# Second cross attention: scores of four heads side by side in four banks, one bank for all other uses

### What does this kernel compute?

```python
q = (query @ W_q).reshape(b, s, H, 2 * DH).transpose(0, 2, 1, 3)
k = (key @ W_k).reshape(b, s, H, 2 * DH).transpose(0, 2, 1, 3)
v = (value @ W_v).reshape(b, s, H, DH).transpose(0, 2, 1, 3)
q1, q2 = (q[..., :DH], q[..., DH:])
k1, k2 = (k[..., :DH], k[..., DH:])
s1 = jnp.einsum('bhqd,bhkd->bhqk', q1, k1) * SCALE + attn_mask
s2 = jnp.einsum('bhqd,bhkd->bhqk', q2, k2) * SCALE + attn_mask
attn = jax.nn.softmax(s1, axis=-1) - lam * jax.nn.softmax(s2, axis=-1)
out = jnp.einsum('bhqk,bhkd->bhqd', attn, v)
rms = jnp.sqrt(jnp.mean(out * out, axis=-1, keepdims=True) + EPS)
out = out / rms * rms_scale * (1.0 - LAMBDA_INIT)
return out.transpose(0, 2, 1, 3).reshape(b, s, H * DH) @ W_o
```

### What does the change do?

The scores of ticks T and T+1 are now issued together at every even tick, by four row groups of 32 rows, into four banks; TensorE waits there until all reductions of tick T-1 are done. The order of pairs within four ticks changes so that ticks T and T+1 hold the same half of four heads; the mask tiles and the indices of the weighted sum follow. The fourth bank comes from the two misc banks, of which one is left: each use waits until the one before it is evicted. The use v moves from tick 4 to tick 3 of sixteen, proj from 12 to 13.

```diff
-        s_bank, t_bank = [sc.ps(f"scores{i}") for i in range(3)], [sc.ps(f"turned{i}") for i in range(2)]
-        av_bank, misc = sc.ps("av"), [sc.ps(f"misc{i}") for i in range(2)]
+        s_bank, t_bank = [sc.ps(f"scores{i}") for i in range(4)], [sc.ps(f"turned{i}") for i in range(2)]
+        av_bank, misc = sc.ps("av"), sc.ps("misc")
...
-            for kind, t0, slot in (("xT", -15, 0), ("cT", -14, 0), ("v", -12, 0), ("q0", -11, 0), ("k0", -9, 0), ("q1", -7, 0), ("k1", -5, 0),
-                                   ("back0", 8, 1), ("back1", 12, 1), ("back2", 16, 1), ("back3", 20, 1), ("turn", 26, 0), ("proj", 28, 0)):
+            for kind, t0, slot in (("xT", -15, 0), ("cT", -14, 0), ("v", -13, 0), ("q0", -11, 0), ("k0", -9, 0), ("q1", -7, 0), ("k1", -5, 0),
+                                   ("back0", 8, 1), ("back1", 12, 1), ("back2", 16, 1), ("back3", 20, 1), ("turn", 26, 0), ("proj", 29, 0)):
...
         def evicted(eng, kind, s):
-            n = at[kind, s]
-            eng.wait_ge(s_free[n % 2], n // 2 + 1)
+            eng.wait_ge(s_free, at[kind, s] + 1)
 
         def heads_of(p):
 
-            return p % PT // 4, 2 * (p % 4 // 2), p % 2
+            return p % PT // 4, 2 * (p % 2), p % 4 // 2
+
+        def masks_of(p):
+
+            return 2 * (p // 4) + p % 2
...
-                            sp.wait_ge(s_ttr, 8 * (g - 3))
+                            sp.wait_ge(s_ttr, 4 * (4 * (g // 2 - 2) + 2 + g % 2 + 1))
...
             def use(kind, s, n):
-                bank = misc[n % 2]
-                if n >= 2:
-                    pe.wait_ge(s_free[n % 2], n // 2)
+                bank = misc
+                if n >= 1:
+                    pe.wait_ge(s_free, n)
...
-                if 0 <= T < NP:
-                    s, (b, a0, j) = T // PT, heads_of(T)
+                if T % 2 == 0 and 0 <= T < NP:
+                    s, b = T // PT, heads_of(T)[0]
                     evicted(pe, f"q{b // 2}", s)
                     evicted(pe, f"k{b // 2}", s)
-                    if T >= 1:
-                        pe.wait_ge(s_ttr, 4 * T - 2)
+                    if T >= 2:
+                        pe.wait_ge(s_ttr, 4 * T)
                     for t in range(NT):
-                        for i in range(2):
-                            r = 32 * (a0 + i)
-                            ins = nc.tensor.matmul(s_bank[(2 * T + i) % 3][:, t * S:(t + 1) * S], QT[r:r + 32, s % 2, b, t * P:(t + 1) * P],
-                                                   KM[r:r + 32, s % 2, j, b, :], start=True, stop=True)
-                            if t == NT - 1:
-                                ins.then_inc(s_sc, 1)
+                        for p in (T, T + 1):
+                            _, a0, j = heads_of(p)
+                            for i in range(2):
+                                r = 32 * (a0 + i)
+                                ins = nc.tensor.matmul(s_bank[(2 * p + i) % 4][:, t * S:(t + 1) * S], QT[r:r + 32, s % 2, b, t * P:(t + 1) * P],
+                                                       KM[r:r + 32, s % 2, j, b, :], start=True, stop=True)
+                                if t == NT - 1:
+                                    ins.then_inc(s_sc, 1)
...
-                                w = (2 * (4 * m + 2 * (a // 2) + j) + a % 2) % 16
+                                w = (2 * (4 * m + 2 * j + a // 2) + a % 2) % 16
```

More of the change, by code:

```diff
@@ L2335, in cross_attention_1 @@
         L = Norms(nc, sc)
-        s_bank, t_bank = [sc.ps(f"scores{i}") for i in range(3)], [sc.ps(f"turned{i}") for i in range(2)]
-        av_bank, misc = sc.ps("av"), [sc.ps(f"misc{i}") for i in range(2)]
[L2338 to L2341, removed]
+        s_bank, t_bank = [sc.ps(f"scores{i}") for i in range(4)], [sc.ps(f"turned{i}") for i in range(2)]
+        av_bank, misc = sc.ps("av"), sc.ps("misc")
+        (s_set, s_sc, s_ttr, s_max, s_exp, s_tr, s_av, s_copy, s_rec, s_rl, s_part, s_o, s_sq, s_ms, s_mse, s_rr, s_on, s_fill, s_y, s_free) = (
+            sc.sem(n) for n in "set sc ttr max exp tr av copy rec rl part o sq ms mse rr on fill y free".split())
+        s_x, s_c, s_mask, s_st, s_wT = ([sc.sem(f"{n}{i}") for i in range(k)] for n, k in (
+            ("x", 4), ("c", 2), ("mask", 4), ("st", 2), ("wT", 2)))
         uses, at = {}, {}
         for T in range(-16, NP + 14):
-            for kind, t0, slot in (("xT", -15, 0), ("cT", -14, 0), ("v", -12, 0), ("q0", -11, 0), ("k0", -9, 0), ("q1", -7, 0), ("k1", -5, 0),
-                                   ("back0", 8, 1), ("back1", 12, 1), ("back2", 16, 1), ("back3", 20, 1), ("turn", 26, 0), ("proj", 28, 0)):
+            for kind, t0, slot in (("xT", -15, 0), ("cT", -14, 0), ("v", -13, 0), ("q0", -11, 0), ("k0", -9, 0), ("q1", -7, 0), ("k1", -5, 0),
+                                   ("back0", 8, 1), ("back1", 12, 1), ("back2", 16, 1), ("back3", 20, 1), ("turn", 26, 0), ("proj", 29, 0)):
                 if (T - t0) % PT == 0 and 0 <= (T - t0) // PT < NB:
@@ L2529, in use @@
                         act.wait_ge(s_fill, at["proj", s - 1] + 1)
-                    nc.scalar.copy({"xT": xT, "cT": cT, "turn": oT2}[kind][:, :, :], two).then_inc(s_free[n % 2], 1)
+                    nc.scalar.copy({"xT": xT, "cT": cT, "turn": oT2}[kind][:, :, :], two).then_inc(s_free, 1)
                 elif kind in ("q0", "q1"):
@@ L2535, in use @@
                         act.wait_ge(s_sc, 32 * (s - 2) + 16 * g + 16)
-                    nc.scalar.activation(QT[:, s % 2, 2 * g:2 * g + 2, :], two, ACT.Copy, scale=DH ** -0.5).then_inc(s_free[n % 2], 1)
+                    nc.scalar.activation(QT[:, s % 2, 2 * g:2 * g + 2, :], two, ACT.Copy, scale=DH ** -0.5).then_inc(s_free, 1)
                 elif kind in ("k0", "k1"):
@@ L2543, in use @@
                         ins = nc.scalar.activation(KM[:, s % 2, j, 2 * g:2 * g + 2, :], two, ACT.Identity, scale=half[:, j:j + 1])
-                    ins.then_inc(s_free[n % 2], 1)
+                    ins.then_inc(s_free, 1)
             for T in ticks:
@@ L2579, in use @@
                     nc.vector.tensor_copy(vp[:, s % 3, :, :, 0:DH], bank[:, :].rearrange("p (t h d) -> p t h d", t=NT, h=H))\
-                        .then_inc(s_free[n % 2], 1)
+                        .then_inc(s_free, 1)
                 elif kind[:4] == "back":
@@ L2596, in use @@
                                             rs[:, m % 2, :, :, :].rearrange("p t j a -> p (t j a)").unsqueeze(2).broadcast_to([P, 16, DH]),
-                                            ALU.mult).then_inc(s_free[n % 2], 1)
-                    dve.wait_ge(s_free[n % 2], n // 2 + 1)
+                                            ALU.mult).then_inc(s_free, 1)
+                    dve.wait_ge(s_free, n + 1)
                     nc.vector.engine_nop().then_inc(s_part, 1)
@@ L2604, in use @@
                     nc.vector.tensor_tensor(z[:, s % 2, :, :], x[:, s % 4, :, :], bank[:, :].rearrange("p (t n) -> p t n", t=NT),
-                                            ALU.add).then_inc(s_free[n % 2], 1)
+                                            ALU.add).then_inc(s_free, 1)
                     evicted(dve, "proj", s)
@@ L2617, in vector @@
                 if 0 <= T < NP:
-                    g = T // 2
+                    g = masks_of(T)
                     dve.wait_ge(s_mask[g % 4], 32 * (g // 4 + 1))
@@ L2627, in vector @@
                         for t in range(NT):
-                            nc.vector.tensor_tensor_reduce(out=E[:, n % 6, t, :], in0=s_bank[n % 3][:, t * S:(t + 1) * S], in1=mask[:, g % 4, i, t, :],
+                            nc.vector.tensor_tensor_reduce(out=E[:, n % 6, t, :], in0=s_bank[n % 4][:, t * S:(t + 1) * S], in1=mask[:, g % 4, i, t, :],
                                                            scale=1.0, scalar=-3.0e38, op0=ALU.add, op1=ALU.max,
```

### Where does the old version spend its time?

The page is one execution under the profiler, slowest core; times in us unless marked ns, Lnnn a source line. Parts: engine busy times, 40 slices in busy tenths (PEclk is TensorE's granted clock), DMA queues, the critical chain, the costliest instruction groups (busy, mean ns, idle before and its releaser), DMA issues. The chain is left out here.

```text
span 5690.8 us, 113130 instructions
## 1 busy us (share of the span) xinstructions
PE 4883.2 (86%) x38113; PEld 3663.6 (64%) x38113; DVE 2957.1 (52%) x12817; ACT 2929.3 (51%) x6767; POOL 1850.3 (33%) x2230
## 2 busy tenths in 40 slices
PE   5899999996995999993899999879999985888794
PEld 3677777775553777772677777757776763455563
DVE  3766666673563344442244444447777772445224
ACT  1867777772663333330455555447777762444233
POOL 1666666663121344443122221102222220111343
PEclk6999999997997999996899999979999996999897
DMA  1000000000012111111588888622222222000224
GB/s 28 3 7 9 9 9 9 7 3 26 29 36 50 38 34 34 34 32 36 137 194 192 194 191 192 154 86 86 86 92 86 88 62 85 23 28 30 59 63 134
DMA packets 648520, 383.53 MB, mean 67 GB/s; under 512 B 276195, under 2 KB 633995, under 8 KB 647696
## 3 DMA queue, kind: packets, MB, share of 16 engines
q1 hardware_dynamic: 639088, 359.47, 24.6%
q0 software_dynamic: 8864, 16.83, 1.0%
HBM read 236.79 MB, written 141.19 MB: 66 GB/s over the span
## 5 line engine op out<-in xcount | busy, mean ns | idle before, releaser
L2559 ACT ACTIVATE xa_E<-xa_E,xa_neg_max 128x256 f32<-128x256 f32 x1024 | 436.8, 501 | 61.4 <-DVE xa_neg_max L2632 61.4
L2628 DVE CUSTOM_DVE_ANT_0 xa_E<-xa_scores,xa_mask 128x256 f32<-128x256 f32 x1024 | 373.1, 420 | 83.0 <-PE xa_scores L2493 83.0
L663 ACT ACTIVATE sa_probs<-sa_scores,sa_minus_top 128x64 f32<-128x64 f32 x1536 | 386.2, 342 | 0.2
L2145 ACT ACTIVATE sa_E<-sa_E,sa_top 128x256 f32<-128x256 f32 x512 | 218.3, 497 | 273.0 <-DVE sa_top L2215 273.0
L461 POOL TENSOR_TENSOR sa_kept<-sa_probs,sa_chosen 128x512 f32<-128x512 f32 x192 | 244.1, 1271 | 213.1 <-ACT sa_probs L663 203.4
L2481 PE MATMUL xa_turned<-xa_ident,xa_E 128*128 128x128 f32 x2048 | 293.2, 279 | 23.3 <-DVE xa_wT L2615 10.5
L1477 POOL TENSOR_TENSOR ff_act<-ff_act,ff_masks 128x512 f32<-128x512 f32 x128 | 162.2, 1267 | 452.8 <-DVE ff_act L1645 443.0
L1638 DVE TENSOR_TENSOR ff_gate_up_second<-ff_gate_up_first,ff_change 128x512 f32<-128x512 f32 x128 | 88.0, 687 | 410.0 <-PE ff_change L1534 344.3
L763 DVE MATCH_REPLACE8 sa_chosen<-sa_top,sa_scores 128x64 f32<-128x64 f32 x1536 | 300.8, 208 | 0.3 <-issue 0.2
L2493 PE MATMUL xa_scores<-xa_KM,xa_QT 32*128 32x256 f32 x2048 | 291.1, 401 | 2.1 <-DVE xa_max L2628 1.1
L2481 PEld LDWEIGHTS xa_turned<-xa_ident,xa_E 128*128 128x128 f32 x2048 | 226.1, 141 | 100.2 <-ACT xa_E L2559 74.9
(11 more groups left out here) (532 smaller groups left out, 13537.3 us busy)
## 6 DMA issues: line engine op xcount, KB each, us to landing
xa_mask<-in_mask_Bx16xSxS_ff_dram SPq DMA_DIRECT2D x256, 256.0 KB, 3.0
rpe_q_rows<-sa_rows_out SPq DMA_DIRECT2D x64, 512.0 KB, 3.8
rpe_k_rows<-sa_rows_out SPq DMA_DIRECT2D x64, 512.0 KB, 5.6
sa_sums<-rpe_sums SPq DMA_DIRECT2D x64, 512.0 KB, 4.9
sa_bq<-rpe_q_rows SPq DMA_DIRECT2D x192, 94.0 KB, 4.2
sa_bk<-rpe_k_rows SPq DMA_DIRECT2D x192, 94.0 KB, 4.2
rpe_sums<-sa_E SPq DMA_DIRECT2D x384, 47.0 KB, 2.1
ff_x<-act SPq DMA_DIRECT2D x48, 256.0 KB, 3.6
```

The lines of the kernel that those rows point to most:

```text
L663: ins = nc.scalar.activation(e[:, n % 2, k * NK:(k + 1) * NK], sS[:, n % 3, k * NK:(k + 1) * NK], ACT.Exp, bias=nb[:, n % 2, k:k + 1], sca ...
L2145: ins = nc.scalar.activation(E[:, 4 * (m % 2) + a, t, :], E[:, 4 * (m % 2) + a, t, :], ACT.Exp, bias=top[:, m % 2, a, t:t + 1])
L2559: ins = nc.scalar.activation(e, e, ACT.Exp, bias=ntop[:, n % 4, i, t:t + 1], scale=1.0)
L2628: nc.vector.tensor_tensor_reduce(out=E[:, n % 6, t, :], in0=s_bank[n % 3][:, t * S:(t + 1) * S], in1=mask[:, g % 4, i, t, :], scale=1.0, s ...
```

### How long did it take before?

| what | value |
|---|---|
| median of 3 runs | 5675.16 us (5672.81 to 5675.53) |
| the profiled execution's own time | 5692.5 us |
| its span in the profile | 5690.8 us |
| its granted TensorE clock, mean | 0.922 of full speed |
| score matmuls of the stage, first to last start | 3760.6 to 4675.4 us |
| TensorE busy over the span (PE) | 4883.2 us (86%) |
| VectorE (DVE), ScalarE (ACT) busy over the span | 2957.1 us (52%), 2929.3 us (51%) |

### What did the forecast say?

TensorE sets the pace before; afterwards round trips over the four banks and the single other bank hold it. Eight pairs sum to 54.9 us, plus 0.5 for signals 55.4 against 57.2, 29 us over sixteen: 5645 us, range 5600 to 5675.

### What happened to the run time?

New time over old: 0.9888, so faster.

The median fell from 5675.34 to 5614.46 us, by 60.9 us: a ratio of 0.9888 with a 95% interval from 0.9871 to 0.9905. In the profiled executions the stage's score matmuls span 3768.9 to 4616.9 us, 848.0 us, where they spanned 914.8 before.

What follows compares the result with a forecast made beforehand.

Steps and rivals of the forecast that it cites:

- 1.8 us a sequence: Second cross attention: a sequence was to take 55.4 us against 57.2, 1.8 less, 29 us over sixteen; chance of faster 0.72.
- TensorE sets the pace and loses 8.5 us of work a sequence: Second cross attention: TensorE busy 889.70 of 915 us; each pair of ticks loses 1.06 us, 136 us in all.
- Most of this comes back as waits: Refilling four banks was to take 5.3 us from scores to scores, 6.3 with evicted averages; the single bank delays projections.
- The averages leave the bank about 4.1 us after the scores, so three pairs take 6.95 us: Pairs with a projection behind averages: projection 1.83 and transposes 0.97 follow the eviction; TensorE has only 5.5 of work.
- The four reductions and the negation: On VectorE, from its first reduction, which starts 1.30 us after the scores: some 1.8 us.
- 0.5 us for signals: Added per sequence to the eight pairs' 54.9 us, giving 55.4.
- The eight pairs: All pairs of ticks of one sequence, summing to 54.9 us before signals were added.
- the other five: Pairs with the weighted sum at 7.3, 7.3, 6.7 and 6.5 us, and the pair without projection at 6.3.
- 57.2 us a sequence before: Starting value for the second cross attention: 915 us in all, 3.57 us a tick.
- Slower, if the round trips cost more: Round trips 0.3 us more in every pair, averages' eviction slipping further: 58 us a sequence, or 5688 us; chance 0.14.

### Why the direction was right and the size too small

The main cause of the measured 60.9 us is that four row groups of TensorE compute scores side by side. With the changed schedule kept and the heads of a batch chosen so that two row groups work, the kernel took 5673.2 us, 0.9992 of the kernel before (0.9978 to 1.0005). A batch of two pairs then took 1.93 us instead of 1.07, and a sequence 56.78 us instead of 53.37: 3.41 of the 4.40 us by which the change had shortened it. The Trainium skill, "TensorE: Matmul & The Clock Gate", Part 3, says that matmuls on distinct row groups run concurrently; the trace agrees: four instructions run in the first 0.1 us of a batch, two with two row groups.

The forecast had 1.8 us a sequence and 29 us in all, less than half of what came. Its mechanism held, work saved on TensorE and a good part of it returned as waits; what failed are terms of its sum:

- *TensorE sets the pace and loses 8.5 us of work a sequence.* Right: its busy time fell from 56.37 to 47.41 us, 8.96 less.
- *Most of this comes back as waits, because four banks are refilled only when all have been read, and because one bank serves all other uses.* Right in kind: TensorE's idle time rose from 1.40 to 5.96 us a sequence, so 4.56 of 8.96 us came back, where 6.7 of 8.5 had been forecast. Four waits for the averages to leave the bank make 3.61 of it. With the averages moved to another bank, the pairs of 6.64 us became 6.11, and were then ended by VectorE's reductions; with the eviction also moved out of that round trip, they fell further, to 5.35 and 5.81. The Trainium skill, "TensorEngine Tiling (Array Packing)", section PSUM Bottleneck, says that the emptying of PSUM may become the limit once tiling has sped TensorE up. The trace agrees for half of the pairs: after the change four of eight wait for VectorE's reads of PSUM.
- *The averages leave the bank about 4.1 us after the scores, so three pairs take 6.95 us.* This is the step that was sized most wrongly: the projection starts 3.84 us after the scores, and the pairs take 6.64, 0.93 us a sequence less together. The terms given for such a pair (4.1, then 1.83 for the projection and 0.97 for the transposes) add to 6.90, not 6.95; the other 0.26 a pair lie in the 4.1. The four reductions and the negation had been put at 1.8 us; from the first reduction to the next operation of VectorE they take 1.57. In the kernel before, that distance is 1.58 us in one tick and 1.79 in the next:

```profile
4405.35 0.42 DVE L2628 CUSTOM_DVE_ANT_0 xa_E<-xa_scores,xa_mask 128x256 f32<-128x256 f32 x1 [0.50 <-PE xa_scores L2493]
...
4406.93 0.69 DVE L2615 COPY xa_wT<-xa_turned 128x512 f32<-128x512 f32 x1
...
4407.61 1.99 PE L2441 MATMUL xa_misc<-xa_vw,xa_ctxT 128*128 128x256 f32 x8
4407.85 0.42 DVE L2628 CUSTOM_DVE_ANT_0 xa_E<-xa_scores,xa_mask 128x256 f32<-128x256 f32 x1 [0.22 <-PE xa_scores L2493]
...
4409.64 0.69 DVE L2579 COPY xa_v_padded<-xa_misc 128x512 f32<-128x512 f32 x1
```

  In the second, the next operation is the copy of v, and the projection of v ends on TensorE just before it (4407.61 + 1.99 = 4409.60): a wait stands there among the work. The forecast does not say where its 1.8 was read, but this tick gives it.
- *0.5 us for signals.* Not there. The steps were distances from start to start, which hold the signals already. The eight pairs had been put at 54.9 and measure 53.37: besides the 0.93, the other five were 0.04 to 0.19 us shorter each, 0.6 together.
- *57.2 us a sequence before.* 57.77 by the trace: 915 us over 256 ticks held the stage's shorter first and last sequences (55.36 us for the first; 50.05 between the first and the last scores of the last).

So the forecast of 1.8 us a sequence missed by 2.6: 0.5 for signals that were counted already, 0.6 in the starting value, 0.9 in the eviction and 0.6 in the other pairs. Over sixteen sequences the 4.40 us would be 70 us; the spans of the score matmuls differ by 66.8 us and the medians by 60.9, and where the last few us lie is not settled, since the profiled execution before was itself 17 us above its median.

- *Slower, if the round trips cost more.* The price of the bank was real: taking one of the two banks away from the kernel before, with nothing gained beside it, cost 26.9 us. The whole changed schedule with two row groups about broke even in the medians, and its sequence was 0.99 us shorter than before, so the batch and its waits seem to pay for the bank they took. That rests on one trace of each kernel. Without the side-by-side scores no gain is clear of noise.

### What carries over to other kernels?

When an engine that was always busy gets less work, price the new schedule by its round trips: go from one synchronising wait to the same wait in the next period, along each engine, and add the longest. Take each step as the distance between starts in the timeline, and look at what ended the gap, or a wait passes for work and the signals are paid twice. To undo a concurrency in a test, take away what makes it possible (here the other row groups), not the order in which it was written.

### What did the runs show of the hardware that was not expected?

The order in which a batch is written did not matter. With the scores of one pair written wholly ahead of the other's, so that the second half of the first two heads' queries stands before the other two heads, a batch still took 1.09 us and four instructions ran in its first 0.1 us, as with the pairs interleaved. The Trainium skill, "TensorE: Matmul & The Clock Gate", Part 3, says that matmuls start in strict program order; by that rule the third and fourth row group should have started only once the second halves of the first two heads had started. In the trace they start ahead of them. The 1.09 us go from the batch's start to the next operation's, so they say the same without the ends of single matmuls, which the profile models. No run shows in which order the compiled program hands the instructions to TensorE, so whether the engine or the compiler passes over a busy row group stays open.

In the run with the averages in another bank, the clock fell to half for about 3 us after a stretch of 6 us in which TensorE was busy for 4.39 us (granted clock 0.51); that pair of ticks took 8.66 instead of 7.15 us. Five such falls cost this run's stage 9.1 us, a good part of the 22.6 us that its shorter sequences promised. In another sequence a stretch with 4.43 us of work was followed by no fall.
